# A two-layer graph network on one core: first gathers out of raw rows, a ring of 26 batches, one-step lags and one-hots of 64 nodes

**Profiler page.** One profiled execution on the slowest core, in us unless ns is written; L12 is line 12 of the kernel. 1 busy time (PEld: TensorE's weight loads), 2 busy tenths in 40 slices (PEclk: granted clock), 3 DMA queues, 4 the chain that ended last, 5 costly groups with the idle time before them and its releaser, 6 DMA issues.

```text
span 4444.1 us, 83771 instructions
## 1 busy us (share of the span) xinstructions
PE 3316.7 (75%) x19078; PEld 2432.7 (55%) x19078; DVE 3465.9 (78%) x5782; ACT 3009.5 (68%) x6621; POOL 3234.3 (73%) x3400
## 2 busy tenths in 40 slices
PE   3877777777777777777767777777777777777775
PEld 2555555545555445555436666666666666666663
DVE  7998888989988888888886666666666666666665
ACT  5877777777777777777675555555555555555555
POOL 2777777777777777777547777777777777777775
PEclk9999999999999999999988888888888888888888
DMA  5777777777777777777753333333333333333334
GB/s 196 207 209 207 208 208 207 208 208 208 209 209 207 206 207 208 207 208 208 188 191 107 104 104 104 107 105 105 104 104 106 105 105 105 106 104 106 105 104 151
DMA packets 372825, 705.97 MB, mean 159 GB/s; under 512 B 83216, under 2 KB 83344, under 8 KB 372768
## 3 DMA queue, kind: packets, MB, share of 16 engines
q1 hardware_dynamic: 265104, 482.27, 35.1%
q0 software_dynamic: 107664, 223.19, 21.6%
HBM read 569.86 MB, written 135.27 MB: 159 GB/s over the span
## 4 chain that ended last, share of the span: by engine, by line
POOL 71%; issue 23%; DVE 2%; DMA 1%; ACT 1%; PE 1%; SPq 0%; DVEq 0%; POOLq 0%; ACTq 0%
POOL gathered L330 70%; DMA gathered<-in_x_rows 1%; DVE stats L648 0%; DMA edges<-x_cols 0%; ACT message L384 0%; DVE mean_var L663 0%; DVE logs L737 0%; DVE logs L793 0%; DMA gathered<-h,src_i 0%; DMA h<-message 0%; POOL gathered L360 0%; PE bank L504 0%; DVE newton L657 0%; PE bank L530 0%; ACT logs L407 0%
## 5 line engine op out<-in xcount | busy, mean ns | idle before, releaser
L330 POOL DMA_INDIRECT gathered<-h,src_i x3328 | 3179.4, 955 | 1102.9 <-issue 1013.7
L480 ACT ACTIVATE start_rows<-gathered,cut_start 128x128 f32<-128x128 f32 x1664 | 648.5, 390 | 876.0 <-DMA gathered<-h,src_i 863.9
L504 PE MATMUL bank<-ident,message 128*128 128x128 f32 x3428 | 602.7, 305 | 274.9 <-DVE acc L755 216.1
L853 DVE TENSOR_TENSOR bank<-bank,edges 128x512 f32<-128x512 f32 x416 | 291.0, 700 | 589.9 <-PE bank L504 585.6
L504 PE MATMUL bank<-ident,start_rows 128*128 128x128 f32 x1664 | 323.5, 320 | 562.4 <-ACT message L482 562.2
L407 ACT ACTIVATE logs<-logs 128x1024 f32<-128x1024 f32 (+1 forms) x418 | 440.5, 1054 | 380.9 <-DVE logs L737 380.9
L530 PE MATMUL bank<-basis,w 128*128 128x512 f32 x832 | 470.2, 647 | 242.2 <-ACT basis L436 239.1
L482 ACT ACTIVATE message<-gathered,cut_rest 128x128 f32<-128x128 f32 x1664 | 641.9, 386 | 0.0
L504 PEld LDWEIGHTS bank<-ident,message 128*128 128x128 f32 x3428 | 436.7, 156 | 372.2 <-ACT message L412 305.5
L504 PEld LDWEIGHTS bank<-ident,start_rows 128*128 128x128 f32 x1664 | 198.4, 154 | 655.9 <-ACT message L482 463.0
L605 PE MATMUL bank<-hot,scan_rows 128*128 128x128 f32 x3328 | 548.1, 316 | 0.0
(11 more groups left out here) (105 smaller groups left out, 5092.6 us busy)
## 6 DMA issues: line engine op xcount, KB each, us to landing
spread<-in_dist_rows SPq DMA_DIRECT2D x416, 256.0 KB, 4.1
edges<-in_edge SPq DMA_DIRECT2D x416, 256.0 KB, 3.2
filtered_edges<-filtered SPq DMA_DIRECT2D x416, 256.0 KB, 2.3
edges<-filtered_edges SPq DMA_DIRECT2D x416, 256.0 KB, 2.6
gathered<-h,src_i POOLq DMA_INDIRECT x3328
h<-message SPq DMA_DIRECT2D x50, 256.0 KB, 2.1
gathered<-in_x_rows SPq DMA_DIRECT2D x25, 256.0 KB, 2.7
edges<-in_x_cols SPq DMA_DIRECT2D x25, 256.0 KB, 3.6
```

What stands on the lines that cost most here:

```text
L330: pool.indirect_dma_start(out=ga[b % 4][:, t * P:(t + 1) * P], out_offset=None, in_=table, in_offset=bass.IndirectOffsetOnAxis(ap=src_i[:, ...
L480: nc.scalar.activation(start_rows[k][:, t * P:(t + 1) * P], ga[u][:, t * P:(t + 1) * P], ACT.Copy, scale=cut_start[:, bass.ds(s * T + t, 1)])
L504: last = nc.tensor.transpose(out_bank[:, t * P:(t + 1) * P], tile_of(t), ident[:])
L853: V.tensor_tensor(bank[k][:], bank[k][:], eb[r][:], ALU.mult).then_inc(start_done, 1)
```

**Old kernel.**

- time, median of 3: 4442.9 us (4440.0 to 4446.77)
- time of the profiled execution: 4445.91 us
- its span in the trace: 4444.1 us
- GpSimd (POOL) busy: 3234.3 us, 73%
- VectorE (DVE) busy: 3465.9 us, 78%
- TensorE (PE) matmuls busy: 3316.7 us, 75%
- ScalarE (ACT) busy: 3009.5 us, 68%
- chain that ended last, by engine: POOL 71%, issue 23%, DVE 2%

**Reference program.**

```python
# first layer
h = relu(layernorm(x))
msg = relu(h[src] + edge_attr)                       # 212500 x 128
z = (1 + eps) * h + segment_sum(msg, dst)
x = x + relu(z @ W01 + b01) @ W02 + b02
# second layer
h = relu(layernorm(x))
bf = exp(-128 * (dist[:, None] - linspace(0, 1, 128)) ** 2)
bf = ssp(ssp(bf @ W11 + b11) @ W12 + b12)            # ssp(v) = softplus(v) - log 2
msg = h[src] * edge_attr * bf * smooth_cutoff(dist)
out = x + ssp(segment_prod(msg, dst) @ W13 + b13)
```

**Patch.**

- The first 18 batches (`PRE`) are gathered out of the raw rows of x, as soon as the indices are in; VectorE and ScalarE normalize them afterwards in the tile, as 18 more groups of the first stage. The other batches of the first edge stage are gathered out of h as before.
- In the first edge stage the gathered rows lie in a ring of 26 tiles in place of 4. GpSimd waits for the landing of the batch before the one just issued and counts it in `rows_in`, on which VectorE waits.
- After the first edge stage the ring holds x by columns, loaded in five parts, and then x1, which stays on chip until the end; its store and its loads go.
- The first edge stage runs with lags of one step between engines in place of two, and VectorE's order in a step is new. Distances are spread, squared and exponentiated two batches at a time. The edge features are copied into PSUM by a product with the identity; the turned messages are no longer made on TensorE.
- One-hots and windows are 64 nodes wide in place of 128, in both edge stages; `place` is reused for the end places. A batch that spans more nodes goes edge by edge.
- Constants are loaded through ScalarE's queue, and the tables that the second edge stage needs are loaded a second time after the first.

```diff
-AW = NN + P + 1
+AW = NN + WIDE + 1                     # WIDE = 64, RING = 26, PRE = 18
...
-        x1_dram = nc.dram_tensor("x1_cols", (NG, P, B), F32, kind="Internal").ap()
...
 # GpSimd
             pool.dma_start(src_i[:], src_t).then_inc(src_in, 16)
-            for tile, dram in consts:
-                pool.dma_start(tile, dram).then_inc(const_in, 16)
-            pool.wait_ge(a_norm, NG)
-            for k in range(2):
-                pool.wait_ge(h0_out[k], landed(NG, k, 2))
             pool.wait_ge(src_in, 16)
             for b in range(NB):
-                wait(pool, added, b - 3)
-                gather(b, h0_dram, g0_in)
+                if b == PRE:
+                    pool.wait_ge(a_norm, NG)
+                    for k in range(2):
+                        pool.wait_ge(h0_out[k], landed(NG, k, 2))
+                wait(pool, added, b - RING + 1)
+                gather(lambda b: held[:, b % RING * B:(b % RING + 1) * B], b, x_flat if b < PRE else h0_dram, g0_in)
+                if b >= 1:
+                    pool.wait_ge(g0_in[(b - 1) % 4], fills(b - 1, (b - 1) % 4, 4, 64))
+                    pool.sem_inc(rows_in, 1)
...
             for b in range(NB):
                 wait(pool, masked, b - 3)
-                gather(b, h1_dram, g1_in)
-            def add_x1(s, u):
-                wait(pool, c_ssp, s + 1)
-                wait(pool, xc_in[u], fills(s, u, 4, 16))
-                wait(pool, out_out[u], fills(s, u, 4, 16) - 16)
-                nc.gpsimd.tensor_tensor(ga[u][:], by_node[u][:], eb[u][:], ALU.add).then_inc(c_sum, 1)
+                gather(lambda b: ga[b % 4], b, h1_dram, g1_in)
+            for g in range(NG):
+                pool.wait_ge(c_ssp, g + 1)
+                nc.gpsimd.tensor_tensor(x1_of(g), top[g % 4], x1_of(g), ALU.add).then_inc(c_sum, 1)
...
 # VectorE, one step of the first edge stage (after)
+            def edges_0(m, slot, k):
+                if live(m, -2, NB + 2):
+                    wait(dve, log_pair, m + 3)
+                if live(m, -2, NB):
+                    V.scalar_tensor_tensor(a1[k], bank[k][:], c11m[:], pair[k][:, 0:B], ALU.add, ALU.max).then_inc(ssp1, 1)
+                if live(m, 0, NB):
+                    wait(dve, filt_out[k], fills(m, k, 2, 16) - 16)
+                    V.scalar_tensor_tensor(fo[k], bank[2 + k][:], c12m[:], pair[k][:, B:2 * B], ALU.add, ALU.max).then_inc(ssp2, 1)
+                if live(m, -3, NB + 2):
+                    wait(dve, exp_pair, m + 4)
+                    V.scalar_tensor_tensor(z, z, EXP_CAP, ..., ALU.min, ALU.min).then_inc(cap_pair, 1)
+                if live(m, 2, NB):
+                    into_acc(first, ready, window, one_edge, acc0, lambda: turn_blocks(mb[k]))
+                if live(m, 0, NB):
+                    wait(dve, rows_in, m + 1)
+                    wait(dve, e_copied, m + 1)
+                    wait(dve, win0, m - 1)
+                    V.tensor_tensor(mb[k][:], held[:, bass.ds(slot * B, B)], bank[5][:], ALU.add).then_inc(added, 1)
+                    one_hot(V, hot[k], place[:, bass.ds(m, 1), :]).then_inc(hot0, 1)
+                    V.tensor_tensor(fo[k], fo[k], bank[4][:], ALU.mult).then_inc(filtered, 1)
...
 # TensorE, first edge stage
-                    turn(bank[5], lambda t: mb[k][:, t * P:(t + 1) * P])
+                    nc.tensor.matmul(bank[5][:], ident[:], eb[r], start=True, stop=True).then_inc(e_copied, 1)
```

More of the change, by code:

```diff
@@ L33 @@
 B = P * T
-UNROLL = 4
+WIDE = 64
+RING = 26
+PRE = 18
+CHUNKS = 5
 LN2 = float(np.log(2.0))
 LN_EPS = 1e-5
+GAMMA = 128.0
+ONSET, CUTOFF = 0.8, 1.0
 EXP_CAP = 2.0 ** 60
 Z_CAP = 40.0
-GAMMA = 128.0
-ONSET, CUTOFF = 0.8, 1.0
 EXP_LN_TABLES = 6
@@ L57, in landed, with pipeline @@
     return per * len(range(slot, n, ring))
[L60 to L65, removed]
+def pipeline(engine, n, tail, step, unroll=4):
+    head, whole = 2 * unroll, n - n % unroll - unroll
+    for s in range(min(head, n)):
+        step(s, s % unroll)
     if head < whole:
[L67 to L71, removed]
+        with engine.Fori(head // unroll, whole // unroll) as turn:
+            for u in range(unroll):
+                step(turn * unroll + u, u)
+    for s in range(max(head, whole), n + tail):
+        step(s, s % unroll)
 def program(nc, x_rows, x_cols, src_t, dst_t, prev_t, next_t, dst_rows, base, dist_t, dist_rows,
@@ L97, in sems, with cut_up @@
             return [sem(f"{name}{i}") for i in range(n)]
+        def cut_up(tile, first, n, width=B):
+            return [tile[:, first + i * width:first + (i + 1) * width] for i in range(n)]
         bank = [ctx.enter_context(nc.psum_tensor(f"bank{i}", [P, B], F32)) for i in range(8)]
@@ L122, in program @@
         code = sb("code", [1, NB], I32)
+        good = sb("good", [P, NB])
         acc = sb("acc", [P, AW])
-        ga = [sb(f"gathered{i}", [P, B]) for i in range(4)]
-        eb = [sb(f"edges{i}", [P, B]) for i in range(4)]
-        mb = [sb(f"message{i}", [P, B]) for i in range(2)]
[L131 to L144, removed]
+        held = sb("held", [P, RING * B])
+        x1 = held[:, 0:NN]
+        work = sb("work", [P, 22 * B])
+        basis = cut_up(work, 0, 4, 2 * B)
+        eb = cut_up(work, 8 * B, 4)
+        pair = cut_up(work, 12 * B, 2, 2 * B)
+        a1 = cut_up(work, 16 * B, 2)
+        hot = cut_up(work, 18 * B, 2, T * WIDE)
+        fo = cut_up(work, 20 * B, 2)
+        mb = [sb(f"message{i}", [P, B]) for i in range(2)]
+        blocks, turned = sb("blocks", [P, B]), sb("turned", [P, B])
+        x_in = cut_up(work, 0, 4)
+        early = work[:, 12 * B:20 * B].bitcast(I32)
+        dst_i, prev_i, base_i = early[:, 0:NC], early[:, NC:2 * NC], early[:, 2 * NC:2 * NC + NB]
+        late = work[:, 4 * B:18 * B]
+        dst_l, prev_l, next_l, dist_l = cut_up(late, 0, 4, NC)
+        ga = cut_up(work, 0, 4)
+        start_rows, scan_rows = cut_up(work, 4 * B, 2), cut_up(work, 6 * B, 2)
+        rest, rest_rows, scan = cut_up(work, 12 * B, 4), mb, fo
+        top = ga
         stats = [sb(f"stats{i}", [P, T, 6]) for i in range(2)]
@@ L241, in logs, with group_of, x1_of @@
             return pair[k][:, first:last]
+        def group_of(j):
+            return x_in[j % 4] if j < NG else held[:, (j - NG) * B:(j - NG + 1) * B]
+        def x1_of(g):
+            return x1[:, g * B:(g + 1) * B]
         @block.sync
         def _(sp):
-            def norm_x(s, u):
-                if isinstance(s, int) and s == 1:
+            for s in range(NG + 3):
+                if s == 1:
                     for tile, dram in first_consts:
@@ L256, in norm_x, with spread @@
                                  mb[k][:]).then_inc(h0_out[k], 16)
-            pipeline(sp, NG, 3, norm_x)
+            def spread(q, r):
+                sp.dma_start(basis[r], dist_rows[bass.ds(q, 2)].rearrange("a c -> (a c)").partition_broadcast(P)).then_inc(spread_in[r], 16)
             def edges_0(s, u):
[L261 to L271, removed]
-                    wait(sp, filtered, b + 1)
-                    sp.dma_start(filt_dram[bass.ds(b, 1)].rearrange("a p c -> (a p) c"), fo[k][:]).then_inc(filt_out[k], 16)
@@ L275, in _ @@
[L275 to L289, removed]
@@ L291, in _ @@
-            sp.wait_ge(e_turned, NB)
-            pipeline(sp, NG, 7, mlp_0)
+                if live(s, 0, NB):
+                    r = u % 4
+                    wait(sp, e_copied, s - 3)
+                    wait(sp, e_turned, s - 3)
+                    sp.dma_start(eb[r], edge[bass.ds(s, 1)].rearrange("a p c -> (a p) c")).then_inc(e_in[r], 16)
+                if u % 2 == 1 and live(s, -7, NB):
+                    wait(sp, z1_done, s + 1)
+                    spread(s + 7, u // 2)
+                if live(s, 5, NB):
+                    b, k = s - 5, (u - 5) % 2
+                    wait(sp, filtered, b + 1)
+                    sp.dma_start(filt_dram[bass.ds(b, 1)].rearrange("a p c -> (a p) c"), fo[k]).then_inc(filt_out[k], 16)
@@ new lines, in _ @@
+            for r in range(4):
+                spread(2 * r, r)
+            pipeline(sp, NB, 5, edges_0, 8)
+            for c in range(CHUNKS):
+                wide = NN // CHUNKS
+                sp.wait_ge(added, min(NB - RING + NG // CHUNKS * (c + 1), NB))
+                sp.dma_start(x1[:, c * wide:(c + 1) * wide], x_cols[:, c * wide:(c + 1) * wide]).then_inc(xb_in[c], 16)
+            sp.wait_ge(acc0, NB)
+            sp.wait_ge(filtered, NB)
+            for tile, dram in tables:
+                sp.dma_start(tile, dram).then_inc(tables_in, 16)
@@ L303, in _ @@
-            sp.wait_ge(b_x1, NG)
+                    sp.dma_start(eb[u], filt_dram[bass.ds(s, 1)].rearrange("a p c -> (a p) c")).then_inc(f_in[u], 16)
             pipeline(sp, NB, 0, edges_1)
[L306 to L318, removed]
+            for g in range(NG):
+                sp.wait_ge(c_sum, g + 1)
+                sp.dma_start(out[g], x1_of(g)).then_inc(out_out, 16)
             for k in range(2):
@@ L386, in norm @@
```

(162 more changed lines are left out.)

367 lines of the change are left out of this document (144 added, 223 removed).

**After the run.** New time over old: 1.134, so slower.

The changed kernel takes 5046.4 us (5003.3 to 5056.7), the kernel before 4441.5 us measured beside it: a ratio of 1.134, 95% interval 1.131 to 1.137. It is slower by 605 us. The profiled execution took 5036.19 us, with a span of 5034.4 us.

What follows compares the result with a forecast made beforehand. The prediction took GpSimd's issuing of gathers to bound the kernel. From 4443 us it took 52 (start), 5 (middle) and 12 (end) and added 8 (GpSimd's wait and count): 4382 us, 8 times in 10 between 4345 and 4440.

Steps and rivals of the forecast that it cites:

- The shorter lags priced at nothing: Both edge stages' one-hots and the reordering by shorter lags: given 0 us, as their engines already wait for the gathers.
- The rival that the sum allowed for: GpSimd's wait and increment cost one more 0.30 us gap a batch: 125 us, about 4499 us; slower had chance 0.10.
- the 8 us that the sum gave back for it: GpSimd's wait for each previous batch's landing and its count: 0.02 us a batch, 8 us lost.
- Start: Before the first gather: up to 70 us saved by gathering raw rows at about 16 us, net 52 us after losses.
- The 10 us allowed for slow early gathers: Early gathers of the first edge stage: 10 us lost as loads of x, stores and tables share the transfers.
- the ring: First edge stage: 8 us lost on the ring filling while VectorE still normalizes 18 more batches.
- End: After the last gathers: 12 us saved, as GpSimd's 25 additions no longer wait 10.1 us for loads of x1.
- Middle: Between the two edge stages, 2192.0 to 2282.7 us: perhaps 5 us saved without the transfers of x1.

**Why the prediction was wrong.**

The main cause of the slowdown is one store that SyncE issues too late. In the first edge stage the changed kernel issues the store of the filtered edges behind the edge load, behind the 512 KB spread of the distances, and behind the waits of both. In the kernel before the store stood behind both as well, but there the waits were over before the tile was complete; with lags of one step the edge load waits for work that TensorE can do only after it. VectorE writes only two tiles in turn for that store, so every second batch it waited 4.2 us for one to land (852.3 us in 205 waits). Putting the store first in SyncE's step, with nothing else altered, brought the kernel from 5046.4 to 4351.5 us.

- *The shorter lags priced at nothing.* The prediction gave the narrower one-hots and the shorter lags no time either way, because they lie on engines that already wait for the gathers. For the lags, this is the step that failed. Having slack of half a microsecond a batch says what may be added to an engine's work before it binds, and nothing on what a new order makes it wait for. VectorE's busy time did fall, from 3466 to 3212 us; its step grew from 5.0 to 6.4 us a batch. What SyncE's transfers wait for, and what waits behind them, was not priced at all.
- *How much the stage forgives.* With the store first, VectorE's additions run from 151.6 to 2115.2 us, 4.73 us a batch, as the gathers let them. Any step below that costs nothing, and the whole of a longer one is paid 415 times. With the spread put directly behind the store VectorE still waited for the store 44 us in 500 us, and the kernel took 4358.6 us; with the spread ahead and its wait gone (4609.2 us) the step was 5.33 us (152.2 to 2365.0), and (5.33 - 4.73) x 415 is 249 us, beside 258 us measured; as changed it was 6.37 us (152.0 to 2794.2), which gives 681 us, beside 695 us measured.
- *Why two small delays cost so much together.* Without a wait, VectorE comes back to a tile 4.8 us after completing it (7.51 us less 2.75 us of waiting, at 1010.76 to 1018.27 us of the changed kernel), and until then the store must be issued and landed. With the store first it is issued 0.16 us after. With the edge load and both waits ahead, but the spread behind, the even batches' stores came about 2 us after and took at most 3.7 us; with the spread ahead and its wait gone, 2.3 and 4.6 us; as changed, 4.2 and 4.9 us (medians from the traces). The last 4.2 us holds a circle: VectorE's wait holds up the second layer's product on TensorE, TensorE's work of the next step stands behind it, and in that work stands the first layer's product for which SyncE waits before the spread, with the store behind. One round of it, from one store's issue at 1002.92 us to that of the next such store at 1013.27 us, took 10.35 us for two batches, where the gathers allow 9.46 us (twice 4.73).
- *The clock in the circle.* TensorE's granted clock from 1000 to 2000 us was 0.82 as changed, beside 0.97 with the spread's wait gone and 0.98 with the store first. After TensorE had stood idle behind VectorE's wait, the copy of an even batch's edges took 2.02 us in 147 of 207 cases, at the lower of the two levels (1.2 GHz), where it takes 1.08 us at the higher (2.4 GHz). The Trainium skill describes a like pattern (page "TensorE: Matmul & The Clock Gate", section "HAM oscillation — how this bites in real kernels"): waits for transfers that come back in each step of a loop let the array's clock fall each time. This trace agrees in the main, with the clock down in 147 of 207 rounds. In the changed kernel two batches took 10.9 us on average where the copy ran at the higher level and 13.5 us where it ran at the lower; with the spread's wait gone 10.4 and 12.4 us, and only 30 of 207 ran at the lower. With that smaller share of low rounds the changed kernel's two batches would average 11.3 us in place of 12.8 us, so by this estimate about 300 of the 437 us between these two cases go with the clock. A long wait and a low clock come together here, and no run varied the one without the other.
- *The rival that the sum allowed for*, that GpSimd's new wait and count cost 0.30 us a batch, did not come true: the gaps between gathers stay at 0.30 us, and the row of 416 batches with the store first is 6.5 us shorter than before. So the 8 us that the sum gave back for it don't show either.
- *The terms of the gain.* They had the right sign at the start and the end, and can be seen with the store first. Start: 52 us were forecast after losses, 74.5 us came from the earlier first gather, and 6.5 us from the row. The 10 us allowed for slow early gathers were some 5 us (72 gathers at a mean of 1012 ns in place of 944), and the ring cost 13.6 us in 24 waits, the longest 6.5 us, both within that shorter row. Holding the first gather back by 64.8 us cost 62.2 us, so the early start is nearly all of the gain. End: 12 us forecast, 6.9 us measured. Middle: 5 us forecast, but it grew by 1.9 us. The second row of gathers, of which nothing was forecast, is 4.0 us shorter. Together 90 us by the spans, where the forecast was 61 us.

**What to carry to other kernels.**

When a change shortens lags or merges transfers, write down for every buffer the time from its last write to its next, and the place of the transfer that frees it in its issuing engine's order. Issue the transfer that frees a buffer ahead of those that only fetch for later steps, and never behind a wait that depends on the engine waiting for that buffer. When lags shrink, read again what each wait ahead of such a transfer stands for: it may now depend on the tile that the transfer is to free. An engine's slack in a trace protects only against more work, not against a new wait.

**What the runs showed of the hardware.**

- The 256 KB store landed in 2.3 us (median) in the kernel before, where the load issued last ahead of it was 2.2 us older. As changed it landed in 4.1 us in odd batches, with a 256 KB edge load issued 0.5 us ahead of it in the same queue, and in 4.9 us in even ones, with the edge load 1.4 us and the 512 KB spread 0.4 us ahead. The Trainium skill says that within one queue of one DMA engine descriptors start in order (page "DMA: Bandwidth & Descriptors", section "Two DMAs through the same engine are not ordered"); the later landing fits it, but no run here separates one queue from sharing the engines, because the run with the spread in ScalarE's queue also issued it at another time.
- GpSimd's wait for the landing of the batch before and its count, once a batch, left no mark on the gathers: 945 ns and a gap of 0.30 us, beside 955 ns and 0.31 us before.
- Gathering from the raw rows while x was being loaded and h stored went at nearly the full pace: 72 gathers took 72.7 us, 1010 ns each on average, and 31.0 us of idle time lay before them, 9.4 us of it for the indices.
